# Cross attention of a decoder on one core: one slot table over all sequences, the next sequence's projections placed in the present one's

## Chip, cores, metric

One NeuronCore of a Trainium2 chip runs the whole program: TensorE, VectorE, ScalarE, GpSimd and SP (SyncE), each with its own instruction queue, and 16 DMA engines. The metric is device time of one execution in microseconds, lower is better.

## What is computed

Two decoder layers over x of 8 x 256 x 256, with a context of 8 x 1601 x 256. Each layer is attention, cross attention and a feed-forward part, each followed by a residual sum and a layer normalisation. The change lies in the cross attention of the first layer alone:

```python
q = (x @ Wq + bq).reshape(b, s, 16, 128)        # 256 rows, 16 heads
k = (ctx @ Wk + bk).reshape(b, se, 4, 128)      # 1601 rows, 4 key heads
v = (ctx @ Wv + bv).reshape(b, se, 4, 128)
q, k = rmsnorm(q, qn_w), rmsnorm(k, kn_w)       # over 128
scores = q @ k^T / sqrt(128) + attention_mask   # each key head serves 4 heads
out = softmax(scores) @ v
x = layernorm(x + out @ Wo)
```

## The kernel before

The kernel runs six stages one after the other, with a barrier of all engines between two: gated linear attention, **cross attention** (`cross_stage`, lines 526 to 1151), experts, rotary attention, memory attention, routed feed-forward. All 512-column PSUM banks are shared by the stages; there are eight.

Precision is kept by splitting each float32 operand into two float16 parts, hi and lo. A product is then three matmuls (hi hi, hi lo, lo hi: `PASSES`). ScalarE makes the hi part out of PSUM, VectorE subtracts it from the same bank to make the lo part, and only then is the bank free.

`cross_stage` loops over the eight sequences with hardware loops. For one sequence it does two things after each other.

**Projections.** The 1601 context rows are 13 tiles of 128 (the last has 65 rows). There are 21 normed units: 13 key tiles and 8 query units (two row tiles times four key heads, 512 columns each), in the order `units`. Of each unit TensorE makes the product (L776, six matmuls of 512 columns), VectorE adds the bias (L1065, into `raw`), ScalarE squares (L946), VectorE sums (L1092) and adds epsilon (L1095), GpSimd takes the power -1/2 (L724) and multiplies (L729, into `nrm`, two buffers), TensorE transposes four blocks (L798), ScalarE and VectorE make the hi and lo parts (L957 and L960, L1083 and L1086). With each key tile goes its value tile (L776 again, L949, L1099). The context itself must be split first, in four chunks, by ScalarE (L929) and VectorE (L1029); its parts lie in the buffer `pT_flat[0]`, which holds probabilities while heads run, so ScalarE waits for `mixed`, the end of the previous sequence's last mix. `raw`, `nrm` and `sq` borrow other buffers as well.

**Heads.** There are 32 (16 heads times two row tiles), in 16 pairs. A head's scores come in four chunks of 512, 512, 512 and 65 columns: three matmuls each (L810), which VectorE reads with the mask added and the maximum kept (L1042, into `sc`, three buffers). ScalarE takes the exponential in two pieces, 1024 and 577 columns (L966). The first eight tiles of the probabilities are split by GpSimd (L746 hi, L748 lo) and turned by two DMA transposes on SP's queue (L687, L691); the other five are turned by TensorE (L829), and split by ScalarE (L992) and VectorE (L1110). The product with the values for a pair (`mix`, L856) is 39 matmuls of 256 columns in eight parts. The reciprocal sums of a pair (L1118, L1119) are spread by two transposes (L839), VectorE divides (L1126), ScalarE and GpSimd split the result (L980, L736), and six matmuls of 256 columns multiply by Wo (`output`, L868).

The heads are written out as 4 slots each; in the slots of head n every engine's code places the scores of head n + 2, the exponential of n + 1, the turned probabilities of n, the mix of the pair before, the division and output of pairs further back. The order within an engine is fixed. The PSUM banks are three for scores, two (`TB`) for all transposes, two for mixes, one for outputs; in the projections two for products, two for values and the same `TB` for transposes.

After the last output VectorE makes the residual sum (L1146) and, during the next sequence's projections, the normalisation (L182 to L192, with GpSimd's L200). SP stores the rows.

At the start SP issues the loads of all weights (L665), biases, the first context, the mask (both row tiles, once for all sequences), the query bias and x. TensorE and ScalarE wait for the weights as a whole (`W_ALL`).

## Time and profile before

| | us |
|---|---|
| Median of 3 runs (3308.9 to 3315.35) | 3312.99 |
| Profiled execution, its own time | 3306.42 |
| Span of the profiled execution | 3304.7 |
| Mean granted TensorE clock in it | 0.954 |

| Engine | busy us | share of the span | instructions |
|---|---|---|---|
| TensorE | 2913.0 | 88% | 21844 |
| VectorE | 2385.2 | 72% | 7068 |
| ScalarE | 1801.4 | 55% | 4141 |
| GpSimd | 1770.9 | 54% | 1531 |

The cross stage runs from 152.9 us (its first load) to some 2180 us. The busy time of TensorE joins the modelled ends of its matmuls, which are longer than their spacing, so its share is no measure of what is left; the distance between starts is. Names of engines in rows: PE is TensorE and PEld its weight loads, DVE is VectorE, ACT is ScalarE, POOL is GpSimd, SPq the DMA queue of SP.

### The profile page before, as it was taken

What the parts mean: (1) busy time and instruction counts of PE and PEld (TensorE: products, weight loads), DVE (VectorE), ACT (ScalarE), POOL (GpSimd) and SP (SyncE); (2) the same over time, 40 slices, a digit from 0 to 9 for tenths busy, and PEclk for the clock granted to TensorE, in tenths of its full rate; (3) what the DMA queues carried; (4) which work ended last, traced back from release to release, by engine and by line L of the source; (5) the groups of instructions that cost most, each with busy time, mean ns of one, the idle gap of its engine ahead of it and who ended that gap; (6) DMA issues with size and microseconds to landing.
All of it is one profiled execution on the core that took longest, in us unless ns stands there. A gap on an engine that the chain in (4) does not pass through costs nothing. (4 is left out here: it accounts for less than half of the span.)

```text
span 3304.7 us, 70666 instructions
## 1 busy us (share of the span) xinstructions
PE 2913.0 (88%) x21844; PEld 2006.7 (61%) x21844; DVE 2385.2 (72%) x7068; ACT 1801.4 (55%) x4141; POOL 1770.9 (54%) x1531
## 2 busy tenths in 40 slices
PE   7679989989989989989989989959589989977989
PEld 6546746746756756756756756746356666665666
DVE  4487777777777777777777777746688888875646
ACT  5455545545545545545545545534276767765544
POOL 0056666666656656656656656610255555547720
PEclk9889999999999999999999999979799999998979
DMA  1225615615615625625625615620334444436510
GB/s 42 74 95 94 100 54 91 102 54 90 101 55 90 100 57 89 98 60 88 98 62 86 97 41 84 97 68 30 101 76 78 79 81 87 84 71 203 172 63 26
DMA packets 770206, 274.16 MB, mean 83 GB/s; under 512 B 714608, under 2 KB 762232, under 8 KB 768252
## 3 DMA queue, kind: packets, MB, share of 16 engines
q1 hardware_dynamic: 769790, 269.11, 41.2%
q8 instruction: 200, 3.28, 0.4%
q14 instruction: 216, 1.77, 0.2%
HBM read 80.27 MB, written 12.58 MB: 28 GB/s over the span
## 5 line engine op out<-in xcount | busy, mean ns | idle before, releaser
L1042 DVE CUSTOM_DVE_ANT_0 cross_sc_sb<-ps,cross_mask_sb 128x512 f32<-128x512 f32 (+1 forms) x1024 | 575.9, 572 | 156.2 <-PE ps L810 134.8
L966 ACT ACTIVATE cross_sc_sb<-cross_sc_sb,cross_nmx_sb 128x1024 f32<-128x1024 f32 (+1 forms) x512 | 493.9, 965 | 319.0 <-DVE cross_nmx_sb L1049 319.0
L856 PE MATMUL ps<-cross_pT_sb,cross_v_hi_sb 128*128 128x256 f16 (+1 forms) x3328 | 598.2, 273 | 20.7 <-DVE cross_pT_sb L1110 16.7
L856 PE MATMUL ps<-cross_pT_sb,cross_v_lo_sb 128*128 128x256 f16 (+1 forms) x1664 | 453.2, 272 | 0.0
L856 PEld LDWEIGHTS ps<-cross_pT_sb,cross_v_hi_sb 128*128 128x128 f16 (+1 forms) x3328 | 313.1, 100 | 122.6 <-DVE cross_pT_sb L1110 24.4
L1110 DVE TENSOR_TENSOR cross_pT_sb<-ps,cross_pT_sb 128x512 f16<-128x512 f32 (+1 forms) x512 | 249.4, 487 | 149.1 <-ACT cross_pT_sb L992 149.0
L810 PE MATMUL ps<-cross_kT_hi_sb,cross_qT_hi_sb 128*128 128x512 f16 (+1 forms) x1024 | 345.0, 338 | 9.9 <-DVE cross_mx_sb L1042 9.4
L746 POOL CAST cross_bq_sb<-cross_sc_sb 128x1024 f16<-128x1024 f32 x256 | 265.6, 1037 | 149.4 <-ACT cross_sc_sb L966 149.4
L810 PE MATMUL ps<-cross_kT_lo_sb,cross_qT_hi_sb 128*128 128x512 f16 (+1 forms) x1024 | 345.5, 337 | 0.0
L810 PE MATMUL ps<-cross_kT_hi_sb,cross_qT_lo_sb 128*128 128x512 f16 (+1 forms) x1024 | 343.3, 337 | 0.0
L992 ACT CAST cross_pT_sb<-ps 128x512 f16<-128x512 f32 (+1 forms) x512 | 212.7, 415 | 174.9 <-PE ps L829 174.7
L736 POOL TENSOR_TENSOR cross_raw_sb<-cross_oT_sb,cross_raw_sb 128x256 f16<-128x256 f32 x128 | 85.9, 671 | 367.3 <-ACT cross_raw_sb L980 367.3
L2262 ACT ACTIVATE rotary_sc_sb<-rotary_sc_sb,rotary_nm_sb 128x128 f32<-128x128 f32 (+1 forms) x512 | 228.1, 447 | 99.7 <-DVE rotary_nm_sb L2341 99.5
L946 ACT ACTIVATE cross_sc_sb<-cross_raw_sb 128x512 f32<-128x512 f32 (+1 forms) x168 | 105.9, 630 | 265.1 <-DVE cross_raw_sb L1065 265.1
L829 PE MATMUL ps<-ident,cross_sc_sb 128*128 128x128 f32 (+1 forms) x1280 | 229.6, 277 | 11.0 <-DVE cross_pT_sb L1110 6.3
L829 PEld LDWEIGHTS ps<-ident,cross_sc_sb 128*128 128x128 f32 (+1 forms) x1280 | 159.1, 140 | 111.9 <-DVE cross_pT_sb L1110 67.3
L2067 POOL TENSOR_TENSOR rotary_rot_sb<-rotary_byc_sb,rotary_bys_sb 128x512 f32<-128x512 f32 x80 | 102.8, 1285 | 208.6 <-DVE rotary_bys_sb L2331 208.6
L724 POOL TENSOR_TENSOR cross_rr_sb<-cross_msq_sb,neg_half 128x4 f32<-128x4 f32 x168 | 169.4, 1008 | 74.7 <-DVE cross_msq_sb L1095 52.3
L748 POOL TENSOR_TENSOR cross_xT_sb<-cross_sc_sb,cross_bq_sb 128x1024 f16<-128x1024 f32 x88 | 187.6, 2132 | 7.1
L748 POOL TENSOR_TENSOR cross_bq_sb<-cross_sc_sb,cross_bq_sb 128x1024 f16<-128x1024 f32 x88 | 187.6, 2131 | 7.1
L729 POOL TENSOR_TENSOR cross_sc_sb<-cross_raw_sb,cross_rr_sb 128x512 f32<-128x512 f32 (+1 forms) x168 | 179.2, 1066 | 15.6 <-PE ps L798 3.2
L776 PE MATMUL ps<-cross_wk_hi_sb,cross_pT_sb 128*128 128x512 f16 (+1 forms) x416 | 148.3, 398 | 37.8 <-DVE cross_pT_sb L1029 37.8
(404 smaller groups left out, 7811.5 us busy)
## 6 DMA issues: line engine op xcount, KB each, us to landing
cross_ctxT_sb<-ctxT SPq DMA_DIRECT2D x8, 1601.0 KB, 7.8
memory_c_in_sb<-ctxT SPq DMA_DIRECT2D x8, 1601.0 KB, 7.0
memory_v_in_sb<-ctx SPq DMA_DIRECT2D x8, 1536.0 KB
cross_bq_sb<-x_bq SPq DMA_DIRECT2D x8, 1024.0 KB, 4.9
cross_pT_sb<-cross_bq_sb SPq DMA_TRANSPOSE x344, 3.1
rows<-gla_xo_sb SPq DMA_DIRECT2D x8, 256.0 KB, 2.1
cross_xb_sb<-rows SPq DMA_DIRECT2D x8, 256.0 KB, 2.8
rows<-cross_xo_sb SPq DMA_DIRECT2D x8, 256.0 KB, 2.4
```

What stands on the lines that cost most here:

```text
L724: pool.tensor_tensor(rr[:, j % 3, :], msq[:, j % 2, :], k.neg_half[:, 0:NKV], ALU.pow)\
L729: pool.tensor_tensor(nrm[j % 2][0:m, :].rearrange("p (g d) -> p g d", g=NKV), raw[j % 3][0:m, :].rearrange("p (g d) -> p g d", g=NKV), rr[ ...
L746: pool.tensor_copy(hi, p).then_inc(split_hi, 1)
L748: pool.tensor_tensor(lo, p, hi, ALU.subtract).then_inc(split_lo, 1)
L810: last = pe.matmul(bank(SB[x % 3])[:, 0:w], qT[q][:, u, (n % G) * P:(n % G + 1) * P], kT[kk][:, g, e0:e0 + w], start=q + kk == 0, stop=q == 1)
L829: last = pe.transpose(t_bank(x)[0:rows[e], (e % G) * P:(e % G + 1) * P], sc[n % 3][:, e * P:e * P + rows[e]], ident[:])
L856: last = pe.matmul(bank(OB[m % 2])[:, 0:2 * P], v[vv][0:rows[e], e, g * HD:(g + 1) * HD], pT(m % 2, pp, e)[0:rows[e]].rearrange("p g s -> ...
L966: ins = act.activation(piece, piece, ACT.Exp, bias=nmx[:, n % 3:n % 3 + 1], accum_out=sums[:, n, part:part + 1])
L992: act.copy(pT_p[m % 2][0][0:r, G * j - DT:G * j - DT + ne, n % 2, :], t_bank(t_index[n, j])[0:r, 0:ne * P].rearrange("p (e s) -> p e s", e ...
L1042: dve.tensor_tensor_reduce(sc[n % 3][:, e0:e0 + w], bank(SB[x % 3])[:, 0:w], mask[:, st, e0:e0 + w], 1.0, -3.0e38, ALU.add, ALU.max, mx[:, ...
L1110: dve.tensor_tensor(lo, t_bank(t_index[n, j])[0:r, 0:ne * P].rearrange("p (e s) -> p e s", e=ne), hi, ALU.subtract).then_inc(t_dve, 1)
L2262: last = act.activation(part, part, ACT.Exp, bias=nm[:, m % 4, st:st + 1], scale=-1.0, accum_out=sums[:, n, st:st + 1])
```

## The change

`cross_stage` is written anew; the other stages are as before. No hardware loop is left in it. All events of all eight sequences are put in tables by slot number, and each engine walks through the same slots:

```python
BND = 24
PERIOD = HEADS * SLOTS - 2 * SLOTS + BND          # 144
base = lambda i: BND + PERIOD * i
V_SLOTS = (-11, -10, -9, -8, -7, -6, -5, -4, -2, 0, 2, 4, 6)
for i in range(B):
    h = base(i)
    for n in range(HEADS):
        for j in range(SLOTS):
            scores_at[h + SLOTS * (n - 2) + j] = (i, n, j)
            if j >= DJ:
                probs_at[h + SLOTS * n + j] = (i, n, j)
        for part in range(2):
            exp_at[h + SLOTS * (n - 1) + 2 * part] = (i, n, part)
        split_at[h + SLOTS * n - 3] = (i, n)
...
    for e in range(ET):
        t = h - BND + e
        key_at[t], raw_at[t + 1], sum_at[t + 2], scaled_at[t + 2], kturn_at[t + 4] = ((i, "k", e),) * 5
    for u in range(UNITS):
        t = h + 16 * u - 24 if u else h - 40 if i else h - 25
        lags = (1, 3, 7, 11) if u or i else (1, 2, 2, 4)
        query_at[t] = raw_at[t + lags[0]] = sum_at[t + lags[1]] = scaled_at[t + lags[2]] = \
            qturn_at[t + lags[3]] = (i, "q", u)
    for w, t in enumerate(V_SLOTS):
        v_at[h + t] = (i, mix_tiles[w])
```

A sequence starts every 144 slots. Counted from its slot 0 (`h`), the scores of its first heads stand from -8 on, those of its last head end at 119. The next sequence's keys are projected in slots 120 to 132 and transposed in 124 to 136, its values in 133 to 150; the last two mixes stand in 120 to 135. The next one's first query is projected in slot 104, its second in 136, the others one every 16 slots among its own heads. The first sequence's keys come with nothing beside them.

What differs in the operations:

- The context has buffers of its own (`ctx_p`), is loaded in four chunks into `c_in`, one every 16 slots, and is split by ScalarE (hi) and GpSimd (lo, two halves of 512 columns for each chunk), in place of ScalarE and VectorE:

```diff
-                    dve.tensor_tensor(ctx_p[1][:, :, e0:e0 + w], ctxT[:, :, e0:e0 + w], ctx_p[0][:, :, e0:e0 + w],
-                                      ALU.subtract).then_inc(ctx_ready, 1)
+                pool.wait_ge(ctx_hi, NC * (i - 1) + c + 1)
+                pool.tensor_tensor(ctx_p[1][:, dc, e0:e0 + w], c_in[:, dc, 0:w], ctx_p[0][:, dc, e0:e0 + w], ALU.subtract)\
+                    .then_inc(ctx_ready, 1)
```

- ScalarE's square carries the scale 1/sqrt(128), and epsilon is added by GpSimd instead of VectorE:

```diff
-                        dve.tensor_scalar(msq[0:m, j % 2, :], msq[0:m, j % 2, :], 1.0 / HD, RMS_EPS,
-                                          ALU.mult, ALU.add).then_inc(ms_ready, 1)
+                pool.tensor_scalar(rr[0:m, x % 4, :], msq[0:m, x % 4, :], RMS_EPS, None, ALU.add).then_inc(ms_made, 1)
+                pool.wait_ge(ms_made, x + 1)
```

- The four chunks of scores carry the running minimum of the negated scores from one to the next, so the reduction over four maxima (L1047) goes away; each chunk waits for the one before it:

```diff
-                    dve.tensor_tensor_reduce(sc[n % 3][:, e0:e0 + w], bank(SB[x % 3])[:, 0:w], mask[:, st, e0:e0 + w],
-                                             1.0, -3.0e38, ALU.add, ALU.max, mx[:, n % 3, c:c + 1])\
+                dve.tensor_tensor_reduce(sc[n % 3][:, e0:e0 + w], s_bank(x)[:, 0:w], mask[:, e0:e0 + w], -1.0,
+                                         3.0e38 if c == 0 else nm[:, n % 3, c - 1:c], ALU.add, ALU.min,
+                                         nm[:, n % 3, c:c + 1]).then_inc(s_read, 1)
```

- Keys and queries go through the three score banks (`s_order`), values, turned units and x through the two transposing banks (`t_order`). `raw` has four buffers (three in `sc[2]` for keys, one for queries), `sq` two, `nrm` two. `qT` holds two units instead of eight.
- The mask buffer holds one row tile and is loaded twice for each sequence (`load_mask`, eight chunks); the query bias holds one key head's 512 columns and is loaded before each of the eight units (`load_bq`). These loads and the context's stand in SP's queue ahead of the DMA transposes of their slot, each behind a wait for a reader:

```python
if 0 <= i < B and 53 <= h < 53 + NC:
    load_mask(i, 1, h - 53)
if 0 <= i < B - 1 and 117 <= h < 117 + NC:
    load_mask(i + 1, 0, h - 117)
if y < len(queries) and t in raw_at and raw_at[t] == queries[y - 1]:
    load_bq(y)
    y += 1
if t - 1 in split_at:
    turn_hi(*split_at[t - 1])
if t - 2 in split_at:
    turn_lo(*split_at[t - 2])
```

- At the start each weight has its own semaphore. The order of loads is x, the first query weights, small ones, the key weights, the first context in four chunks, the value weights, the mask, the rest; the weights are split in the slots 3 to 10, the keys' and first query's before them.
- The residual sum and the statistics stand in slot 141, the normalisation in place in slot 145.

## Rows read from the trace of the kernel before

**Rows 1.** The residual sum's tile, one line: durations, first and last start

```profile
L1146 DVE SCALAR_TENSOR_TENSOR cross_z_sb<-ps,cross_xr_sb x8: 691/692/693, 429.2 to 2173.4; 128x512 f32<-128x512 f32 x8
```

**Rows 2.** Windows, one sequence long: length, then PE, PEld, DVE, ACT, POOL, clock

```profile
928.00:1177.00 249.00, 230.91 (x1588) 153.34 (x1588) 189.06 (x543) 132.84 (x285) 156.82 (x124) 0.98 0.47 82
```

**Rows 3.** Timeline of PE inside a pair of heads: start, length, line

```profile
560.67 0.38 PE L856 MATMUL ps<-cross_pT_sb,cross_v_hi_sb 128*128 128x256 f16 x2
...
561.00 0.38 PE L810 MATMUL ps<-cross_kT_hi_sb,cross_qT_hi_sb 128*128 128x512 f16 x1
...
562.62 0.60 PE L829 MATMUL ps<-ident,cross_sc_sb 128*128 128x128 f32 x4
563.06 0.38 PE L856 MATMUL ps<-cross_pT_sb,cross_v_hi_sb 128*128 128x256 f16 x2
```

**Rows 4.** Timeline of PE: the same place of two pairs in succession

```profile
564.37 0.38 PE L810 MATMUL ps<-cross_kT_hi_sb,cross_qT_lo_sb 128*128 128x512 f16 x1
564.80 0.32 PE L829 MATMUL ps<-ident,cross_sc_sb 128*65 128x128 f32 x1
...
575.58 0.32 PE L829 MATMUL ps<-ident,cross_sc_sb 128*65 128x128 f32 x1
```

**Rows 5.** Timeline from one sequence to the next

```profile
427.04 0.27 PE L868 MATMUL ps<-cross_wo_hi_sb,cross_raw_sb 128*128 128x256 f16 x1
...
432.05 0.60 PE L776 MATMUL ps<-cross_wk_hi_sb,cross_pT_sb 128*128 128x512 f16 x1 [2.95 <-DVE cross_pT_sb L1029]
```

**Rows 6.** Windows of the step, the projections and the heads, columns of rows 2

```profile
425.00:434.00 9.00, 5.09 (x33) 3.09 (x31) 2.35 (x3) 1.83 (x3) 0.67 (x1) 0.78 0.03 9
434.00:491.00 57.00, 52.64 (x267) 27.32 (x266) 50.84 (x96) 29.14 (x52) 39.38 (x38) 0.97 0.11 39
491.00:674.00 183.00, 174.77 (x1294) 124.03 (x1292) 136.09 (x444) 102.03 (x230) 116.74 (x85) 0.98 0.60 99
```

**Rows 7.** Timeline of PE in the projections, every second transposed unit

```profile
469.20 0.63 PE L798 MATMUL ps<-ident,cross_sc_sb 128*128 128x128 f32 x4 [0.16 <-DVE cross_kT_lo_sb L1083]
...
474.31 0.63 PE L798 MATMUL ps<-ident,cross_sc_sb 128*128 128x128 f32 x4 [0.16 <-DVE cross_kT_lo_sb L1083]
```

**Rows 8.** Lines by shape, DVE, one sequence: busy, mean ns, idle before

```profile
L1042 DVE CUSTOM_DVE_ANT_0 cross_sc_sb<-ps,cross_mask_sb 128x512 f32<-128x512 f32 x96 | 65.2, 689 | 16.7 <-PE ps L810 14.2 <-issue 2.3
...
L1029 DVE TENSOR_TENSOR cross_pT_sb<-cross_ctxT_sb,cross_pT_sb 128x1024 f16<-128x1024 f32 x3 | 3.7, 1226 | 1.0 <-ACT cross_pT_sb L929 0.8 <-DVE cross_xo_sb L192 0.2
```

**Rows 9.** Lines by shape, POOL, whole span, columns of rows 8

```profile
L746 POOL CAST cross_bq_sb<-cross_sc_sb 128x1024 f16<-128x1024 f32 x256 | 265.6, 1037 | 149.4 <-ACT cross_sc_sb L966 149.4
L748 POOL TENSOR_TENSOR cross_xT_sb<-cross_sc_sb,cross_bq_sb 128x1024 f16<-128x1024 f32 x88 | 187.6, 2132 | 7.1
...
L729 POOL TENSOR_TENSOR cross_sc_sb<-cross_raw_sb,cross_rr_sb 128x512 f32<-128x512 f32 x160 | 170.9, 1068 | 15.0 <-PE ps L798 3.2
...
L724 POOL TENSOR_TENSOR cross_rr_sb<-cross_msq_sb,neg_half 128x4 f32<-128x4 f32 x168 | 169.4, 1008 | 74.7 <-DVE cross_msq_sb L1095 52.3 <-PE ps L798 20.9
...
L736 POOL TENSOR_TENSOR cross_raw_sb<-cross_oT_sb,cross_raw_sb 128x256 f16<-128x256 f32 x128 | 85.9, 671 | 367.3 <-ACT cross_raw_sb L980 367.3
...
L1654 POOL TENSOR_SCALAR memory_any_sb<-memory_nm_sb 128x1 f32<-128x1 f32 x16 | 3.8, 236 | 10.5 <-ACT memory_sc_sb L1777 9.3
```

**Rows 10.** The sums' tile, 560 to 590 us: ns min/median/max, first, last

```profile
L1118 DVE TENSOR_TENSOR cross_rsum_sb<-cross_sums_sb x3: 981/984/986, 566.6 to 588.2; 128x2 f32<-128x2 f32 x3
L1119 DVE RECIPROCAL cross_rsum_sb<-cross_rsum_sb x3: 166/166/167, 567.6 to 589.2; 128x2 f32<-128x2 f32 x3
```

**Rows 11.** Timeline of the stage's start: first load, first projection

```profile
152.87 0.38 SPq L665 DMA_DIRECT2D cross_sc_sb<-x_wk  x1
...
187.33 0.61 PE L776 MATMUL ps<-cross_wk_hi_sb,cross_pT_sb 128*128 128x512 f16 x1 [7.51 <-DVE cross_pT_sb L1029]
```

**Rows 12.** DMA issues: number, KB each, us from issue to landing

```profile
cross_sc_sb<-x_wk SPq DMA_DIRECT2D x1, 512.0 KB, 3.7
...
cross_xb_sb<-rows SPq DMA_DIRECT2D x8, 256.0 KB, 2.8
```

More of the change, by code:

```diff
@@ L545, in cross_stage @@
     HEADS = UNITS * G
[L546 to L571 removed]
+    PAIRS = HEADS // 2
+    SLOTS = (ET + G - 1) // G
+    N = NKV * HD
     DJ = 2
@@ new lines, in cross_stage @@
+    slots = range(FIRST, LAST)
+    s_order, t_order = [], []
+    for t in slots:
+        for table in (probs_at, kturn_at, spread_at, v_at, qturn_at, xturn_at):
+            if t in table:
+                t_order.append(("probs" if table is probs_at else "r" if table is spread_at else "v" if table is v_at
+                                else "x" if table is xturn_at else "turn", table[t]))
+        for table in (scores_at, key_at, query_at):
+            if t in table:
+                s_order.append(table[t])
@@ new lines, in bank_read, with score_bank, product @@
+            def bank_read(x):
+                if x >= 2:
+                    if t_order[x - 2][0] == "r":
+                        pe.wait_ge(t_act, x - 1)
+                    else:
+                        pe.wait_ge(t_dve, d_count[x - 2])
+            def score_bank(what):
+                x = s_index[what]
+                if x >= 3:
+                    pe.wait_ge(s_read, x - 2)
+                return s_bank(x)
+            def product(out, left, right, m, l0, r0):
+                for dc in range(DC):
+                    for lp, rp in PASSES:
+                        last = pe.matmul(out[0:m, :], left[lp][:, dc, l0:l0 + m], right[rp][:, dc, r0:r0 + N],
+                                         start=dc + lp + rp == 0, stop=dc == DC - 1 and lp == 1)
+                return last
@@ new lines, in value, with turn @@
+            def value(i, e):
+                x = t_index["v", (i, e)]
+                pe.wait_ge(w_ready, w_index["v"] + 1)
+                bank_read(x)
+                product(t_bank(x), ctx_p, wv_p, rows[e], e * P, 0).then_inc(t_ps, 1)
+            def turn(what):
+                y, x = u_index[what], t_index["turn", what]
+                m = rows[what[2]] if what[1] == "k" else P
+                pe.wait_ge(nrm_ready, y + 1)
+                bank_read(x)
+                for g in range(NKV):
+                    last = pe.transpose(t_bank(x)[:, g * P:g * P + m], nrm[y % 2][0:m, g * P:(g + 1) * P],
+                                        ident[0:m, 0:m])
+                last.then_inc(t_ps, 1)
@@ new lines, in value_bias @@
+            def value_bias():
+                pe.wait_ge(bv_ready, 1)
+                for x in range(2):
+                    pe.wait_ge(w_loaded["o", x], 16)
+                    for h in range(NH // 2 * x, NH // 2 * (x + 1)):
+                        last = pe.matmul(ps[:, YB, 0:D], bv_b[:, h // G, :], wo_in[x][:, h % (NH // 2), :],
+                                         start=h == 0, stop=h == NH - 1)
+                last.then_inc(bias_ps, 1)
+            for t in slots:
+                if t in probs_at:
+                    turn_probs(*probs_at[t])
+                if t in kturn_at:
+                    turn(kturn_at[t])
+                if t in mix_at:
+                    mix(*mix_at[t])
+                if t in spread_at:
+                    spread(*spread_at[t])
+                if t in v_at:
+                    value(*v_at[t])
+                if t in qturn_at:
+                    turn(qturn_at[t])
+                if t in xturn_at:
+                    turn_x(xturn_at[t])
+                if t in scores_at:
+                    scores(*scores_at[t])
+                if t in key_at:
+                    key(key_at[t])
+                if t in query_at:
+                    query(query_at[t])
+                if t in out_at:
+                    output(*out_at[t])
+                if t == 14:
+                    value_bias()
```

1124 lines of the change are left out of this document (605 added, 519 removed).

## The prediction

> **What bounds the kernel now.** I read the views in the order of the rows. The span is 3304.7 us and the profiled execution took 3306.4 us (the table). The change touches one stage of six, the cross attention. Its eight residual sums lie between 429.2 and 2173.4 us, which is (2173.4 - 429.2) / 7 = 249.2 us for one sequence, eight sums, seven distances [rows 1]. In such a stretch TensorE is busy for 230.9 of 249 us, VectorE for 189, ScalarE for 133, GpSimd for 157 [rows 2]. TensorE's ends are modelled, so its real need comes from the spacing of starts.
>
> Where nothing waits, six 512-column products and three 256-column ones take 561.00 to 562.62, three 256-column ones take 560.67 to 561.00, and four transposes take 562.62 to 563.06 [rows 3]. That is 0.215, 0.11 and 0.11 us each. A sequence issues 1588 matmuls [rows 2]; by the code 492 are wide (126 + 78 projections, 288 scores), 720 have 256 columns (624 mixes, 96 outputs), 280 are transposes and 96 are scores of 65 columns (0.027 us by proportion). The sum is 105.8 + 79.2 + 30.8 + 2.6 = 218.4 us. So **30.8 us of each sequence are waits**, although the engine looks 93% busy. They lie in three places:
>
> - The heads. A pair of heads takes 575.58 - 564.80 = 10.78 us [rows 4] and needs 18 x 0.215 + 6 x 0.027 + 57 x 0.11 = 10.30. It loses 0.48, visible at 564.37 to 564.80 (0.43 for a product of 0.215), where a transpose waits until VectorE has taken the low part out of one of two PSUM banks. Over 15 pairs that is 7.2 us.
> - The step from one sequence to the next. The last output product of the steady chain starts at 427.04, the first projection at 432.05, behind VectorE's split of the context (2.95 us idle before it) [rows 5], and the granted clock of 425 to 434 is 0.78 [rows 6]: part of it runs at the 1.2 GHz level, before and after an idle engine. That is some 5 us, plus about as much at the low clock.
> - The projections. A query and a key unit together take 474.31 - 469.20 = 5.11 us [rows 7]; TensorE needs 18 x 0.215 + 8 x 0.11 = 4.75. From 434 to 491 us VectorE is busy for 50.84 of 57 us, 89% [rows 6], with operations of 0.69 us each on a whole bank [rows 8]: here it sets the pace. The rest of the 30.8 us is the filling of the pipeline after it.
>
> **The change part by part.** Slots of the four score chunks of a head are numbered over all sequences; a sequence gets 144, of which the last 24 belong already to the next one's keys.
>
> *Nothing of TensorE's work goes away*: the same 1588 matmuls, 218.4 us. It is the floor. The pair structure of the heads is kept slot by slot, so I keep its 7.2 us.
>
> *The queries* (eight units of 1.3 us product and 0.44 us transposes) go one to each 16 slots. VectorE is busy 136 of 183 us among the heads [rows 6] and gets three operations of about 0.7 more in four heads, so this costs TensorE its own time and little else. I take 1 us of new waits in a sequence, between 0 and 5 (the 0.48 of a pair, for ten pairs).
>
> *The keys* go into slots 120 to 132. TensorE has in slots 120 to 135: 13 keys 16.8, 12 turned units 5.3, the mixes of two pairs 8.6, transposes of probabilities and sums 1.5, three outputs 2.0, three values 3.9, in all 38.1 us. VectorE has 43 whole-bank operations of 0.69 and some 4 us of small ones: 34 us. GpSimd has 13 keys, each with a new small addition, a power of 1.008 and a multiplication of 1.068 [rows 9]. The small addition is not in the cross stage before; a row of another stage has 0.236 us for 128x1 [rows 9], bounds 0.17 (VectorE's small reciprocal [rows 10]) and 1.0 (as the power). With three hand-overs of 0.05 a key is 2.5 us, 32.2 in all; one head's split (1.037 + 2.132: 3.2) and three low parts of 0.671 [rows 9] make 37.4 us. An in-order engine that sets the pace reached 89% [rows 6]: 42 us, so **3.9 us of waits**, between 0 and 9 (each key also waiting for the transpose of the one two before it, which frees the buffer).
>
> *The values* go to slots 133 to 150, through the two banks that also turn the probabilities. Slots 136 to 151 give TensorE scores 8.1, ten values 12.9, a query 1.3, turns and transposes 2.0, an output 0.7: 25.0 us. VectorE has 28 whole-bank operations (19.3) and about 6 us of small ones, normalisation included: 25.3, at 89% 28.4 us. So **3.4 us of waits**, between 0 and 6.
>
> *The context's split.* ScalarE's half goes among the heads, where ScalarE is busy for 102 of 183 us [rows 6]. VectorE's half, 1.226 for 128x1024 [rows 8], moves to GpSimd, where the same subtraction takes 2.132 [rows 9]: some 7 us in a sequence, into an engine that is busy for 117 of 183 us among the heads [rows 6]. Cover: free GpSimd time; if it were gone, the split probabilities would be late for the mixes. The Trainium skill's page "GPSIMD Engine Reference" (section 4.1, Engine selection) advises VectorE for elementwise work, since GpSimd takes about twice as long with two inputs. The two rows agree with that (a factor of 1.74), and by that rule the move is a loss of 3 us of engine time, yet the sum is the same as long as GpSimd is not the last.
>
> *A shared resource.* The addition of two pairs of sums, 128x2, takes VectorE 0.984 us (median), the reciprocal on the same shape 0.166 [rows 10], in a stretch that GpSimd fills with two-input subtractions of 2.13 us [rows 9]. This operation stays, with its 0.8 us. The Trainium skill's page "SBUF — State Buffer" describes such a lock between a VectorE operation with two SBUF inputs and a GpSimd operation that reads SBUF; the row agrees. By that page moving the context's subtraction changes who holds the ports, which I count at nothing in the sum.
>
> *New loads.* SP's queue gets, for each sequence, eight mask chunks, eight query biases of 256 KB and four context chunks of which each waits for a reader, in front of the probabilities' transposes. The mask of the second half must land within about four slots (5.4 us); a like load of 256 KB lands in 2.8 us [rows 12]. I take 0.5 us, between 0 and 4.
>
> The filling of the heads' pipeline, the clock at its low level and the wait for the context go away. The period becomes 218.4 + 7.2 + 3.9 + 3.4 + 1.5 = **234.4 us, 14.8 less; seven times, 103 us**.
>
> *The start.* The queue's first weight load is issued at 152.87 and the first projection starts at 187.33 [rows 11]; the first 512 KB land after 3.7 us [rows 12]. Before, all weights, context and biases must land and be split. After, the key weights are the ninth load, with 1.25 MB ahead (about 3 us), then three splits: I take the first key at 165 (160 to 172). Then nothing runs beside the first keys; VectorE has 38 whole-bank operations, 12 us of weight and context splits and 16 us of the rest, 54.6 us, at 89% 61 us up to slot 24, so 226. Slots 24 to 120 of that sequence then need 218.4 - 38.1 - 14.2 (slots 136 to 143) + 7.2 = 173.3: slot 120 at 399. Before, the same place is 12.6 us of work ahead of 427.04 [rows 5], at 414.5. Gain **15 us**, between 0 and 28. The tail of the last sequence is the same work.
>
> Sum: 103 + 15 = 118; 3306.4 - 118 = 3188. The median of the runs shown is 3313.0, 6.6 above the profiled execution, so the forecast is **3195 us**.
>
> **The rivals.**
>
> *The boundary is bound by its small engines.* GpSimd's chain for a key waits for TensorE's transpose each time (3.1 us instead of 2.5) and VectorE falls behind with values: waits of 9 + 6 instead of 7.3, the period 242. For it: three engines have 34 to 38 us each in the same 16 slots. Against it: four raw buffers and four slots between product and turn. Gain 7 x 7.1 + 10 = 60: 3253. Chance 0.2 for 3225 to 3262.
>
> *Everything packs.* The small operations fit and no more than the 7.2 us remain: period 226 to 229, gain 141 to 160 with the start: 3153 to 3172. For it: no engine has more work than TensorE. Against it: VectorE was only 89% busy where it set the pace. Chance 0.17 for under 3175.
>
> *Slower than before: SP's queue.* Some 19 loads of a sequence wait for DVE or GpSimd in front of two transposes each. If each held them for one slot (1.35 us) and the mixes waited for all of it, that is 25.7 us a sequence, 11 more than is gained: about 3313 + 7 x 11 - 15 = 3375. It decides from 0.8 us per load on. Against it: transposes are due six slots after the split, and now no mix waits long for a DMA. Chance 0.04.
>
> *It does not do what it says.* The keys stand in 16 slots that hold no scores, so these are not within heads; and if an in-order wait there stops TensorE as the old start did, the gain is only the start's 15 us and the low clock. 3275 to 3306: chance 0.05, about 0.02 of it within 0.2%.
>
> **How the numbers follow.** The forecast's case, 3175 to 3225, has 0.54. The range leaves out most of the packed case's lower end and the last two: **3152 to 3258**. A measurement here tells 0.2% (6.6 us) from no change. Faster: 0.54 + 0.2 + 0.17 + 0.03 = 0.94; same 0.02; slower 0.04.
>
> **What would show it.** The spacing of the residual sums should be 234 us (229 to 242). The spacing of pairs in the heads should stay at 10.8 us, and 1.7 more where a query is inside. In the stretch of the keys, TensorE's waits should name GpSimd's multiplication, some 4 us; in the stretch of the first scores they should name VectorE's low parts. The granted clock should be above 0.98 throughout and the first key at 160 to 172 us. I am wrong if pairs take over 11.2 us, if mixes wait for DMA, or if waits for GpSimd exceed 9 us a sequence.

## The result, and the profile after

| kernel | median, us | runs | profiled execution, span |
|---|---|---|---|
| before | 3312.6 | 4 (3308.9 to 3315.4) | 3306.4, 3304.7 |
| changed | 3276.2 | 4 (3269.7 to 3280.9) | 3275.05, 3273.3 |

The ratio is 0.989, with a 95% interval of 0.987 to 0.9909: 1.1% faster, where 3.6% was forecast. 3276 lies outside the range of 3152 to 3258.

The residual sums of the changed kernel are the first reading (tile view; count, min/median/max of one in ns, first and last start). They answer to [rows 1].

```profile
L1269 DVE SCALAR_TENSOR_TENSOR cross_z_sb<-ps,cross_xb_sb x4: 684/684/687, 476.5 to 1939.4; 128x512 f32<-128x512 f32 x4
L1269 DVE SCALAR_TENSOR_TENSOR cross_z_sb<-ps,cross_xr_sb x4: 687/687/690, 720.6 to 2138.2; 128x512 f32<-128x512 f32 x4
```

From 476.5 to 1939.4 are six sequences: 243.8 us each, against 249.2 before and 234.4 forecast. The last comes at 2138.2 instead of 2173.4, 35.2 us sooner. Of that 1.7 us lie in the stage ahead (first load at 151.19 instead of 152.87), and what follows the last sum, where nothing is edited but the tail of this stage, took 1135.1 us instead of 1131.3, so that the span gained 31.4. The first key product of the second sequence (slot 120) starts at 418.2; forecast was 399, and before the same place was at 414.5 by the prediction's working. So the miss has two parts: 7 x 9.4 = 66 us in the period and 19 us at the start, 85 of the 87 us between 3275.05 and the 3188 of the sum.

A period can be cut in three at starts on TensorE: the first key product (slot 120), the first scores of the next sequence (slot 136), the scores sixteen slots further (slot 152), and the next period's first key product. In the second period of the changed kernel:

```profile
662.32 0.38 PE L879 MATMUL ps<-cross_wk_hi_sb,cross_ctx_hi_sb 128*128 128x512 f16 x1
...
709.09 0.38 PE L936 MATMUL ps<-cross_kT_hi_sb,cross_qT_hi_sb 128*128 128x512 f16 x1
...
741.90 0.38 PE L936 MATMUL ps<-cross_kT_hi_sb,cross_qT_hi_sb 128*128 128x512 f16 x1
...
907.06 0.38 PE L879 MATMUL ps<-cross_wk_hi_sb,cross_ctx_hi_sb 128*128 128x512 f16 x1
```

Means of six periods, in us (the forecast's terms put together the same way, its 0.5 for loads with the values; its slots begin a little ahead of these starts, by an estimate from the products between them less than 1 us, and the residual sums cut the period elsewhere, so that a mean can differ by 0.1):

| kernel | keys | values, first scores | heads | period |
|---|---|---|---|---|
| forecast | 42.0 | 28.9 | 163.5 | 234.4 |
| changed | 46.8 | 31.8 | 165.2 | 243.8 |
| e1, below | 46.7 | 27.9 | 165.2 | 239.8 |
| e2, below | 42.9 | 30.8 | 165.2 | 238.9 |
| e3, below | 42.4 | 31.9 | 165.2 | 239.5 |
| e5, below | 42.2 | 27.7 | 165.3 | 235.2 |

The 9.4 us are thus 4.8 in the keys, 2.9 in the values and first scores, and 1.7 in the heads. In the changed kernel the keys took 46.8 us in every period and the heads 165.1 to 165.4, but the values' stretch 30.2 to 32.8. So a difference of under 1 us between two periods' means says nothing unless the keys or the heads show it.

The next view is busy time by stretch (us of PE, PEld, DVE, ACT, POOL with counts; granted clock; DMA share; GB/s): a whole sequence, its first 30 us of heads, the rest of the heads, the keys, and the first 72 us of the stage.

```profile
477.00:720.00 243.00, 226.32 (x1585) 152.50 (x1584) 174.09 (x484) 133.48 (x284) 167.38 (x153) 0.99 0.51 95
725.00:755.00 30.00, 25.54 (x148) 15.16 (x147) 22.36 (x62) 15.55 (x32) 16.72 (x13) 0.89 0.50 110
755.00:907.00 152.00, 146.90 (x1106) 105.50 (x1104) 109.11 (x341) 89.85 (x198) 110.94 (x92) 1.00 0.66 116
907.00:952.00 45.00, 39.72 (x255) 25.11 (x253) 29.78 (x54) 20.75 (x40) 35.52 (x45) 1.00 0.22 32
170.00:242.00 72.00, 55.24 (x265) 29.55 (x263) 50.29 (x82) 34.96 (x54) 42.23 (x46) 0.95 0.16 52
```

TensorE has its 1588 matmuls as before [rows 2] (a few records are missing). The low clock has not gone: 0.89 in the 30 us behind the boundary. TensorE's waits in one period, 720.6 to 965.4 (waits view: us in total, times, longest):

```profile
PE ps L945 <- DVE cross_pT_sb L1219: 7.2, 9, 2.7
PE ps L912 <- POOL cross_xo_sb L810: 2.3, 4, 0.9
PE ps L912 <- POOL cross_nrm_sb L810: 1.6, 2, 1.1
PE ps L972 <- DVE cross_pT_sb L1219: 1.4, 1, 1.4
PE ps L954 <- DVE cross_pT_sb L1219: 1.3, 1, 1.3
PE ps L936 <- DVE cross_nm_sb L1239: 1.1, 1, 1.1
```

No wait names a DMA, so SP's queue is out. The waits for GpSimd's multiplication are 3.9 us, as forecast, though their stretch is 4.8 us longer than forecast. The largest single wait, 2.7 us, is for VectorE, at the third slot of the next sequence's heads. Here it is, in the timelines of PE, DVE and POOL (start, duration, engine, line; in brackets the idle time before and who ended it):

```profile
730.78 0.45 PE L945 MATMUL ps<-ident,cross_sc_sb 128*65 128x128 f32 x1 [2.73 <-DVE cross_pT_sb L1219]
731.38 1.09 PE L912 MATMUL ps<-ident,cross_xo_sb 128*128 128x128 f32 x4
...
732.44 0.62 PE L879 MATMUL ps<-cross_wv_hi_sb,cross_ctx_hi_sb 128*128 128x512 f16 x1
732.85 0.63 PE L879 MATMUL ps<-cross_wv_lo_sb,cross_ctx_hi_sb 128*128 128x512 f16 x1
...
727.12 2.91 DVE L1288 TENSOR_SCALAR cross_z_sb<-cross_z_sb,cross_mv_sb,cross_rstd_sb 128x256 f32<-128x256 f32 x2
729.96 0.68 DVE L1219 TENSOR_TENSOR cross_pT_sb<-ps,cross_pT_sb 128x512 f16<-128x512 f32 x1
...
727.76 2.13 POOL L828 TENSOR_TENSOR cross_stage_sb<-cross_sc_sb,cross_stage_sb 128x1024 f16<-128x1024 f32 x1
```

VectorE's normalisation of the finished sequence (L1288, two operations) takes 2.91 us and ends at 730.03, just behind the end of GpSimd's split at 729.89. The low part for which TensorE waits (L1219, 729.96) stands behind it in VectorE's queue. Afterwards two wide products start 0.41 us apart, not 0.215 [rows 3]: the 1.2 GHz level, with a granted clock of 0.50 from 731 to 737 us. At that level six us hold some 3 us of work (an estimate from the two spacings), but part of it is made up, as later waits get shorter; e1 below shows what it costs in the end.

The start. DVE and POOL during the first keys, then TensorE behind the last of them:

```profile
178.46 1.22 DVE L1301 SCALAR_TENSOR_TENSOR cross_wv_lo_sb<-cross_sc_sb,cross_wv_hi_sb 128x1024 f16<-128x1024 f32 x1
...
178.46 1.32 POOL L803 TENSOR_SCALAR cross_rr_sb<-cross_msq_sb 128x4 f32<-128x4 f32 x1
...
189.03 0.23 POOL L803 TENSOR_SCALAR cross_rr_sb<-cross_msq_sb 128x4 f32<-128x4 f32 x1
...
215.48 3.62 PE L1002 MATMUL ps<-cross_pT_sb,cross_spread_sb 128*128 128x256 f32 x16
218.93 3.62 PE L1002 MATMUL ps<-cross_stage_sb,cross_spread_sb 128*128 128x256 f32 x16
```

A small addition of 0.23 us lasts 1.32 when VectorE splits a weight at the same moment, and the 32 products of the values' bias (L1002) stand for 6.9 us on TensorE's path, behind the keys. In the kernel before they (L760) stood ahead of the first projection at 187.33 [rows 11], which waited for the context's split anyway:

```profile
171.29 5.07 PE L760 MATMUL ps<-cross_kT_hi_sb,cross_raw_sb 128*128 128x256 f32 x16 [25.59 <-DVEq L1012]
```

### The profile page after: what moved, and what is told of

It reads as the page before. It is cut to its first block and busy times, and to the rows that moved or that the text cites. A ratio compares the mean times of both kernels' runs of the same rounds, so it can differ in the third digit from the quotient of the medians.

```text
span 3273.3 us, 65076 instructions
## 1 busy us (share of the span) xinstructions
PE 2894.6 (88%) x21844; PEld 2004.9 (61%) x21844; DVE 2269.9 (69%) x6618; ACT 1805.4 (55%) x4143; POOL 1863.6 (57%) x1755
## 5 line engine op out<-in xcount | busy, mean ns | idle before, releaser
L972 PE MATMUL ps<-cross_pT_sb,cross_v_sb 128*128 128x256 f16 (+1 forms) x4992 | 708.8, 273 | 12.6 <-DVE cross_pT_sb L1219 11.4
L972 PEld LDWEIGHTS ps<-cross_pT_sb,cross_v_sb 128*128 128x128 f16 (+1 forms) x4992 | 472.7, 98 | 127.8 <-DVE cross_pT_sb L1219 15.0
L826 POOL CAST cross_stage_sb<-cross_sc_sb 128x1024 f16<-128x1024 f32 x256 | 265.7, 1038 | 461.8 <-ACT cross_sc_sb L1096 461.6
L1239 DVE CUSTOM_DVE_ANT_0 cross_sc_sb<-ps,cross_mask_sb,cross_nm_sb 128x512 f32<-128x512 f32 (+1 forms) x768 | 453.5, 590 | 106.6 <-PE ps L936 104.9
L828 POOL TENSOR_TENSOR cross_stage_sb<-cross_sc_sb,cross_stage_sb 128x1024 f16<-128x1024 f32 x176 | 375.4, 2133 | 14.2
L1219 DVE TENSOR_TENSOR cross_pT_sb<-ps,cross_pT_sb 128x512 f16<-128x512 f32 (+1 forms) x512 | 249.5, 487 | 158.1 <-ACT cross_pT_sb L1079 151.2
L1239 DVE CUSTOM_DVE_ANT_0 cross_sc_sb<-ps,cross_mask_sb 128x512 f32<-128x512 f32 x256 | 176.7, 690 | 50.0 <-PE ps L936 43.4
L805 POOL TENSOR_TENSOR cross_rr_sb<-cross_rr_sb,neg_half 128x4 f32<-128x4 f32 x168 | 173.8, 1034 | 14.0
L828 POOL TENSOR_TENSOR cross_z_sb<-cross_sc_sb,cross_stage_sb 128x1024 f16<-128x1024 f32 x80 | 170.7, 2133 | 6.5
L2539 DVE CUSTOM_DVE_ANT_0 rotary_sc_sb<-ps,rotary_cm_sb 128x128 f32<-128x128 f32 (+1 forms) x512 | 161.1, 352 | 6.8 <-PE ps L2372 5.9
L2544 DVE SCALAR_TENSOR_TENSOR rotary_pT_lo_sb<-ps,rotary_pT_hi_sb 128x384 f16<-128x384 f32 x256 | 141.3, 552 | 19.3 <-ACT rotary_pT_hi_sb L2468 18.8
```

Of the source, the lines that this page charges most:

```text
L805: pool.tensor_tensor(rr[0:m, x % 4, :], rr[0:m, x % 4, :], k.neg_half[0:m, 0:NKV], ALU.pow)\
L826: pool.tensor_copy(hi, p).then_inc(split_hi, 1)
L828: pool.tensor_tensor(lo, p, hi, ALU.subtract).then_inc(split_lo, 1)
L972: last = pe.matmul(ps[:, OB[m % 2], 0:2 * P], v[vv][0:rows[e], e, g * HD:(g + 1) * HD], pT(m % 2, pp, e)[0:rows[e]].rearrange("p g s -> p ...
L1219: dve.tensor_tensor(lo, t_bank(x)[0:r, 0:ne * P].rearrange("p (e s) -> p e s", e=ne), hi, ALU.subtract)\
L1239: dve.tensor_tensor_reduce(sc[n % 3][:, e0:e0 + w], s_bank(x)[:, 0:w], mask[:, e0:e0 + w], -1.0, 3.0e38 if c == 0 else nm[:, n % 3, c - 1: ...
```

## The experiments

Every kernel starts from the changed one; times are medians. The before kernel, run beside them, had 3307.3, 3310.6 and 3311.1 us in the three groups. For the period, six distances of residual sums are taken, as above. The time behind the last residual sum, which no edit reaches but for its first few us, was between 1127.3 and 1139.7 us in the profiled executions, so prices of a few us are read inside the stage.

**One move each, at the boundary.**

e1_late:

```diff
-                if h == 1 and 1 <= i <= B:
+                if h == 4 and 1 <= i <= B:
                     normalised(i - 1)
```

(the same for SP's `store`, and the slots end four later)

> The changed kernel with one move: VectorE's normalisation of the finished sequence (and SyncE's store of it) three slots later, from the slot in which GpSimd splits head 1 of the next sequence to the slot after that split is over. Theory A (the two engines lock each other out of a shared port: the 2.91 us normalisation beside GpSimd's subtraction, and the 2.9 us wait and the low clock that follow it on TensorE): the normalisation takes about 0.75 us in all, the wait of 2.7 us at the third slot of the heads and the 1.2 GHz stretch behind it go, 4 to 6 us per boundary, 28 to 42 us in all: 3234 to 3248. Theory B (VectorE is simply full in these slots, whatever stands there; the normalisation only moves its load three slots on): the same wait comes back three slots later, period 243 to 244, 3270 to 3281.

Measured: 3247.7, ratio 0.9813 (0.9795 to 0.9832); period (1920.6 - 481.6) / 6 = 239.8. The normalisation and TensorE's largest waits, 721.6 to 961.4:

```profile
734.07 0.73 DVE L1288 TENSOR_SCALAR cross_z_sb<-cross_z_sb,cross_mv_sb,cross_rstd_sb 128x256 f32<-128x256 f32 x2
```

```profile
PE ps L945 <- DVE cross_pT_sb L1219: 4.8, 9, 0.7
PE ps L912 <- POOL cross_xo_sb L810: 2.3, 4, 0.9
PE ps L912 <- POOL cross_nrm_sb L810: 1.6, 2, 1.1
```

2.91 us became 0.73, the long wait is gone, and nothing of it came back later. The gain lies in the values' stretch alone, which is now 27.9 us in every period instead of 30.2 to 32.8. Of 4.0 us per sequence, 2.4 are this wait; most of the rest, up to 1.6, goes with the clock (0.89 became 1.00 in the same 30 us, as in the combined run below). Theory A holds, at its lower end: VectorE was not full, it was held up.

e2_sum_first and e3_turn_later:

```diff
                 if t in raw_at:
                     raw_rows(raw_at[t])
+                if t in sum_at:
+                    sum_squares(sum_at[t])
                 if t in probs_at:
...
-                if t in sum_at:
-                    sum_squares(sum_at[t])
```

```diff
-            key_at[t], raw_at[t + 1], sum_at[t + 2], scaled_at[t + 2], kturn_at[t + 4] = ((i, "k", e),) * 5
+            key_at[t], raw_at[t + 1], sum_at[t + 2], scaled_at[t + 2], kturn_at[t + 5] = ((i, "k", e),) * 5
```

> The changed kernel with one move: on VectorE the sum of squares of a key stands right behind the biased copy, ahead of the low part of an earlier key's turn, so that GpSimd gets its input without waiting for TensorE and ScalarE. Theory A (the key stretch is a loop of waits: turn, high part, low part, sum, power, multiplication): the waits of TensorE on GpSimd's multiplication fall from 7.5 to about 3 us per sequence, 25 to 35 us in all: 3241 to 3251. Theory B (GpSimd's own work sets the pace: 0.23 + 1.03 + 1.04 us per key with its hand-overs is 2.5 us): within 5 us of the changed kernel, 3270 to 3281, and the wait falls on the same multiplication. The first key stretch, beside the weight splits, should stay at 3.5 us per key by B, and fall to 3.0 by A.

> The changed kernel with one number changed: a key's turn five slots behind its projection instead of four. Theory A (latency: the chain of a key is too long for its four slots, but each engine has room): the waits on the multiplication shrink by a slot's length once per stretch and then the engines run ahead, 3 to 6 us per sequence, 3235 to 3255. Theory B (a rate: GpSimd needs 2.5 us for each of 13 keys, more than TensorE's slots): one slot of slack is used up after the first keys, at most 1.5 us per sequence, 3264 to 3276.

Measured: 3242.6, ratio 0.98 (0.9784 to 0.9817), period 238.9; and 3243.3, ratio 0.9801 (0.9784 to 0.9817), period 239.6. TensorE's waits in one period of e2:

```profile
PE ps L945 <- DVE cross_pT_sb L1219: 7.2, 9, 2.7
PE ps L879 <- DVE cross_v_sb L1211: 1.5, 2, 1.3
PE ps L972 <- DVE cross_pT_sb L1219: 1.4, 1, 1.4
...
PE ps L912 <- POOL cross_xo_sb L810: 0.2, 1, 0.2
```

3.9 us of waits for the multiplication became 0.2, and in e3 none is left. The keys' stretch fell from 46.8 us to 42.9 and 42.4. GpSimd has all its work as before, so its rate did not bind, and theory B falls in both. What bound is a loop, seen in the key stretch of the changed kernel (DVE, then POOL):

```profile
923.12 0.69 DVE L1219 TENSOR_TENSOR cross_pT_sb<-ps,cross_pT_sb 128x512 f16<-128x512 f32 x1 [0.94 <-ACT cross_pT_sb L1079]
923.72 0.68 DVE L1196 TENSOR_TENSOR cross_kT_lo_sb<-ps,cross_kT_hi_sb 128x512 f16<-128x512 f32 x1
924.32 0.67 DVE L1187 TENSOR_REDUCE cross_msq_sb<-cross_sq_sb 128x4 f32<-128x512 f32 x1
...
925.08 0.23 POOL L803 TENSOR_SCALAR cross_rr_sb<-cross_msq_sb 128x4 f32<-128x4 f32 x1 [1.27 <-DVE cross_msq_sb L1187]
```

VectorE waits for ScalarE, does two low parts, and only then the sum for which GpSimd has stood idle for 1.27 us. The low part of the key in turn waits for a turn that GpSimd's multiplication released. Either cut opens the loop. The first sequence's key stretch did not gain: TensorE's waits on the multiplication there stay at 15.0 us in e2 against 15.5, so this part of theory A missed, and what binds there is another thing (see the start, below).

e5_all_three, the three moves together:

> The changed kernel with the three moves that helped one by one: the normalisation three slots later, the sum of squares ahead of the low part, and the keys' turn at five slots. Alone they gave periods of 239.8, 238.9 and 239.6 us against 243.8. Theory A (the sum's place and the turn's lag cure one and the same loop of the key stretch, in which a key's chain is longer than its four slots): they do not add, period 243.8 - 4.0 - 4.9 = 234.9 or up to 1 less, 3208 to 3218. Theory B (they cure two different waits, one of order and one of latency): they add, 243.8 - 4.0 - 4.9 - 4.2 = 230.7, 3180 to 3192.

Measured: 3217.3, ratio 0.9721 (0.9702 to 0.9741), period (1886.3 - 475.8) / 6 = 235.1. Theory A had 234.9: e2 and e3 cure one loop, e1 another thing. The keys then take 42.2 us, hardly less than with e3 alone, and the values and first scores 27.7. One sequence of it, and the 30 us behind the boundary:

```profile
711.10:946.10 235.00, 224.27 (x1590) 153.00 (x1588) 171.44 (x486) 133.34 (x284) 168.28 (x154) 1.00 0.56 98
716.00:746.00 30.00, 27.70 (x188) 17.90 (x188) 23.49 (x71) 18.54 (x39) 21.09 (x17) 1.00 0.59 125
```

The same engines do the same work in 8.7 us less, and the clock is full over the whole sequence.

**The query's place in the heads.**

e4_query_later, e6_query_two_later (11 becomes 12, 13) and e12_query_sooner (9, on top of e11 below):

```diff
-            lags = (1, 3, 7, 11) if u or i else (1, 2, 2, 4)
+            lags = (1, 3, 7, 12) if u or i else (1, 2, 2, 4)
```

> The changed kernel with one number changed: a query's turn twelve slots behind its projection instead of eleven, so that VectorE's low part of the query does not stand ahead of the low part of the odd head's first probabilities. Theory A (VectorE's order: that low part waits 0.7 us for ScalarE in each second pair, and TensorE's mix waits 0.75 to 0.9 us there against 0.45 in pairs without a query): 0.3 us x 7 queries = 2 us per sequence, 16 us in all: 3258 to 3264. Theory B (the query only adds work, wherever it stands): within 3 us of the changed kernel.

> The changed kernel with one number changed: a query's turn thirteen slots behind its projection, in a slot that has no turn of probabilities (eleven and twelve both fall where VectorE carries low parts of probabilities, narrow maxima or the division). Theory A (a query's low part on VectorE delays whatever stands behind it in its slot, and only a slot with room hides it; at twelve it delayed the division instead of the maxima): the wait in query pairs falls from 0.8 us to the 0.45 of pairs without a query, 2 us per sequence, 3255 to 3265. Theory B (VectorE's load in these pairs is the limit, the place does not matter): within 4 us of the changed kernel, 3272 to 3280.

> The same as the run before it in this group (three moves and the spread bias) and a query's turn nine slots behind its projection instead of eleven: a slot without a turn of probabilities, as in the run at thirteen, but with no spread of the sums two turns behind it in the same pair of banks. Theory A (thirteen lost because the spread of the sums had to wait for the query's low part in the bank two turns back; the idea of a free slot was right): the query pairs fall from 0.8 to about 0.5 us of waits, 2 us per sequence, 3194 to 3200. Theory B (the low part of the query costs VectorE's queue its 0.75 us wherever it stands): 3208 to 3216. Theory C (GpSimd's scaling starts at seven slots and takes 2.3 us, so the turn waits for it): 0.5 to 1 us more per query, 3235 to 3265.

Measured: e4 3277.4 (0.9911, 0.9894 to 0.9927), period 243.5; e6 3320.5 (1.0029, 1.0016 to 1.0042), period 249.1; e12 3365.8 (1.0168, 1.0138 to 1.0198), period (2019.8 - 490.3) / 6 = 254.9 against 235.1 without the edit. None is better. In the changed kernel a pair with a query reads so (DVE, ACT, PE):

```profile
806.50 0.75 DVE L1199 SCALAR_TENSOR_TENSOR cross_qT_lo_sb<-ps,cross_qk_w_sb,cross_qT_hi_sb 128x512 f16<-128x512 f32 x1 [0.30 <-ACT cross_qT_hi_sb L1049]
...
807.67 1.15 ACT L1096 ACTIVATE cross_sc_sb<-cross_sc_sb,cross_nmx_sb 128x1024 f32<-128x1024 f32 x1 [1.21 <-DVE cross_nmx_sb L1244]
...
798.82 0.29 PE L945 MATMUL ps<-ident,cross_sc_sb 128*65 128x128 f32 x1
810.56 0.30 PE L945 MATMUL ps<-ident,cross_sc_sb 128*65 128x128 f32 x1 [0.65 <-DVE cross_pT_sb L1219]
822.57 0.29 PE L945 MATMUL ps<-ident,cross_sc_sb 128*65 128x128 f32 x1
```

The low part of the query delays the maxima, these ScalarE's exponential by 1.21 us, and this the high part that TensorE's pair needs. At 12 TensorE's waits on L1219 rise from 7.2 to 8.3 us a period and the heads take 166.3 us instead of 165.2, so theory A of e4 falls. The total did not show it, since the values' stretch happened to be 1.3 us shorter. That the low part now delays the division was read from the order and not tested. At 13 the heads take 170.2 us, and both theories of e6 missed: the low part waits 1.06 us for ScalarE itself, and the spread of the sums meets it in its bank:

```profile
800.44 0.41 PE L954 MATMUL ps<-ident,cross_rsum_sb 128*128 128x128 f32 x2 [0.33 <-DVE cross_qT_lo_sb L1199]
802.47 0.30 PE L945 MATMUL ps<-ident,cross_sc_sb 128*65 128x128 f32 x1 [0.98 <-DVE cross_pT_sb L1219]
```

At 9, theory C, and more than it priced (3235 to 3265): TensorE reaches the turn before GpSimd has scaled, and the wait costs more than its own length (e12, PE, then one stretch):

```profile
828.16 0.66 PE L912 MATMUL ps<-ident,cross_nrm_sb 128*128 128x128 f32 x4 [2.05 <-POOL cross_nrm_sb L810]
...
828.98 0.63 PE L936 MATMUL ps<-cross_kT_lo_sb,cross_qT_hi_sb 128*128 128x512 f16 x1
829.41 0.63 PE L936 MATMUL ps<-cross_kT_hi_sb,cross_qT_lo_sb 128*128 128x512 f16 x1
...
832.40 0.38 PE L936 MATMUL ps<-cross_kT_hi_sb,cross_qT_hi_sb 128*128 128x512 f16 x1
```

```profile
827.00:833.00 6.00, 4.84 (x23) 3.31 (x24) 1.59 (x4) 1.48 (x3) 4.15 (x3) 0.72 0.51 98
```

Behind 2.05 us of idle TensorE the products start 0.43 us apart for about 3 us, then at 0.22 again: 19.8 us a period for eight such turns, 2.5 us each. The eight waits are 15.1 us in the waits view, 1.9 us each. So the place matters more than the work, and theory B of e4, by which it would not matter, falls too, although e4's own time agreed with it.

**Parts undone.**

e7_addition_back, e10_context_low_back:

```diff
-                pool.tensor_scalar(rr[0:m, x % 4, :], msq[0:m, x % 4, :], RMS_EPS, None, ALU.add).then_inc(ms_made, 1)
...
+                dve.wait_ge(sum_made, x + 1)
+                dve.tensor_scalar(rr[0:m, x % 4, :], msq[0:m, x % 4, :], RMS_EPS, None, ALU.add)\
+                   .then_inc(ms_made, 1)
```

```diff
-                pool.wait_ge(ctx_hi, NC * (i - 1) + c + 1)
-                pool.tensor_tensor(ctx_p[1][:, dc, e0:e0 + w], c_in[:, dc, 0:w], ctx_p[0][:, dc, e0:e0 + w], ALU.subtract)\
+                dve.wait_ge(ctx_hi, NC * (i - 1) + c + 1)
+                dve.tensor_tensor(ctx_p[1][:, dc, e0:e0 + w], c_in[:, dc, 0:w], ctx_p[0][:, dc, e0:e0 + w], ALU.subtract)\
```

(in e7 VectorE's sum also waits for GpSimd's multiplication four units back, since the sums' buffer is now written by VectorE)

> The changed kernel with one part of the change undone: the small addition ahead of the power is on VectorE again, where it stood before, right behind the sum of squares. In the trace it takes GpSimd 0.23 us, but 1.14 to 1.32 us where VectorE runs a split of two SBUF operands at that moment (the first key stretch). Theory A (the chain of a key is what binds): GpSimd's part of it falls from 2.5 to 2.2 us and VectorE's rises by about 0.2, the key stretches gain 1 to 2 us each and the start 3 to 6: 3254 to 3268. Theory B (VectorE's queue binds, every instruction more on it counts): 13 keys and 8 queries x 0.2 us more, 2 to 4 us per sequence lost, 3290 to 3305.

> The changed kernel with one part undone: the low part of the next context's split (eight subtractions a sequence) is VectorE's again, in the same slots among the heads, instead of GpSimd's. Theory A (the prediction's: the work fits anywhere among the heads, GpSimd is never last there): period within 1 us of 243.8, 3268 to 3283. Theory B (VectorE's order binds in the pairs: what is put into its queue delays the low part of the odd head; and two SBUF operands beside GpSimd's subtraction make it 2 us long): six of eight pairs of slots lose 0.5 to 1.5 us each, period 247 to 252, 3300 to 3335.

Measured: e7 3274.6 (0.9895, 0.9874 to 0.9915), period (1944.8 - 483.2) / 6 = 243.6; e10 3284.8 (0.9926, 0.9897 to 0.9955), period 245.0. The addition's place is worth nothing in sum: the keys gain 0.7 us a period (46.1) and the heads lose 0.6 (165.8). Both theories of e7 missed. The context's low part on VectorE costs 1.6 us a period in the heads (166.8); TensorE's waits on L1219 are 8.6 against 7.2. Both theories of e10 missed, from either side: VectorE's queue does bind, but weakly, and moving this work to GpSimd was a small gain.

**The start.**

e8_split_one_operand (the low parts of six weights are left out, a scaled copy stands in their place) and e9_bias_spread:

```diff
-                dve.scalar_tensor_tensor(t_[1][:, a, b], w, WSCALE, t_[0][:, a, b], ALU.mult, ALU.subtract)\
-                   .then_inc(w_ready, 1)
+                if what in ("k", ("q", 0)):
+                    dve.scalar_tensor_tensor(t_[1][:, a, b], w, WSCALE, t_[0][:, a, b], ALU.mult, ALU.subtract)\
+                       .then_inc(w_ready, 1)
+                else:
+                    dve.tensor_scalar(t_[1][:, a, b], w, WSCALE / 4096, None, ALU.mult).then_inc(w_ready, 1)
```

```diff
-                if t == 14:
-                    value_bias()
+                if 5 <= t < 13:
+                    value_bias(t - 5)
```

> The changed kernel with work left out: for six of the eight weight parts (all but the keys' and the first queries') the low part is not the remainder of the split but a scaled copy of the weight, one operand instead of two. It is a price for the start alone. Theory A (the start was mis-sized because the six splits of two SBUF operands, 1.23 and 2.29 us each, both fill VectorE's queue between the keys and hold GpSimd up at the same time): a key slot falls from 3.5 to about 2.8 us, the first scores' slot from 239 to about 230 us, 7 to 12 us in all and nothing per period: 3264 to 3269. Theory B (transfers and ScalarE's high parts set the start): within 3 us of the changed kernel.

> The changed kernel with one move at the start: the 32 products that make the bias of the values (128x256 in four-byte numbers, 6.9 us in one block at 215.5 to 222.4 us, in slot 14 behind the last key) are issued four at a time in slots 5 to 12, between the keys, where TensorE waits 1.1 to 2.2 us in each slot for GpSimd's multiplication. Before the change they ran while TensorE waited for weights anyway; their 6.9 us on the path stand in no term of the prediction. Theory A (they are on the path behind the keys and fit into the waits between them): the first turn of probabilities comes 5 to 7 us sooner after the first key, 3269 to 3272, nothing per period. Theory B (VectorE or GpSimd is late after the keys, so that the same time comes back as waits on values and scores): within 2 us of the changed kernel.

Measured: 3268.3 (0.987, 0.9852 to 0.9889) and 3266.4 (0.9869, 0.984 to 0.9898). From the first key product to slot 120 of the same sequence the changed kernel takes 418.2 - 168.6 = 249.7 us, e8 245.4, e9 244.9. So the splits cost 4.3 us beyond a scaled copy, and 4.8 of the bias' 6.9 us were on the path. Both theories A have the cause right; by these distances their gains, 7 to 12 and 5 to 7 us, are a little high. The medians fell by 7.9 and 9.8 us; what goes beyond the distances is scatter of the parts that neither edit reaches. In e8 even the copy holds GpSimd up (DVE, POOL); the undisturbed power takes 1.03:

```profile
200.98 1.23 DVE L1305 TENSOR_SCALAR cross_wo_lo_sb<-cross_stage_sb 128x2048 f16<-128x2048 f32 x1 [1.28 <-ACT cross_wo_hi_sb L1127]
...
200.63 1.61 POOL L805 TENSOR_TENSOR cross_rr_sb<-cross_rr_sb,neg_half 128x4 f32<-128x4 f32 x1
```

e11_three_and_bias, e5 with e9:

> The three moves of the combined run (normalisation three slots later, sum first, keys' turn at five slots) and the bias products spread over slots 5 to 12. By the sum of the parts: 3217 and 5 to 7 us less, 3210 to 3213; if the keys' waits at the start have moved to VectorE's low part with the later turn, the products still fit into them.

Measured: 3210.6, ratio 0.9694 (0.9665 to 0.9723), 3.1% faster than before and 2.0% faster than the changed kernel. It has the lowest time of all, though its interval overlaps with that of e5. The start, 243.1 us against 248.5 in e5, shows the bias' gain once more.

## Why the prediction was wrong, point by point

- **No work goes away, floor 218.4 us; the pairs keep their 7.2 us.** Right. Two pairs take 822.57 - 798.82 = 23.75 us against 2 x 10.78 + 1.73 = 23.3.
- **The queries, 1 us.** Nearly: the heads take 165.2 us instead of 163.5. The moves to 9, 12 and 13 slots showed that the place matters more than the work. What makes up the 1.7 us was not taken apart.
- **The keys, 3.9 us, on GpSimd's multiplication. A step that failed, and the largest of the period.** The wait was 3.9 us and named that line, but this agreement is luck: the term was priced as GpSimd's load at 89%, and the stretch was 4.8 us longer than forecast, since VectorE's low parts were late too (L954, 1.3) and short waits do not show in that view. The cause was misread. e3 gave back 4.4 us and e2 3.9 with no work taken away: it was latency in a loop of four engines.
- **The values and first scores, 3.4 us. A step that failed.** The term was VectorE's load, and counted the normalisation as one of its small ones at its undisturbed time, and the shared resource "at nothing in the sum". The normalisation met GpSimd's split: 2.7 us of wait, and the clock that "goes away" came back. The stretch took 2.9 us more than forecast; e1 took 3.9 us off it and 28 us off the whole.
- **The start, 15 us of gain. A step that failed.** It was 4 us of loss. The first key came at 168.6, 3.6 us after the value taken but within 160 to 172 (170 to 177 in the experiments). Up to the scores of slot 24 (240.2) it took some 71 us instead of 61: the 32 bias products, formerly in a stretch in which TensorE waited for weights, were in no term (e9: 4.8 us), and GpSimd, held up by the splits, was not costed here at all (e8: 4.3 us). The slots 24 to 120 took 178 us instead of 173. These 5 us and the late first key were not taken apart.
- **Loads of mask and biases, 0.5 us.** Right as far as the traces tell: no mix waited for a DMA.

The forecast's period of 234.4 is what e5 reaches (235.1), with three moves and no work removed. The sum of loads was a good estimate of what the engines can do, not of what this order does. The likelier rival (period 242, 3253) named the right mechanism for the keys, each waiting for a transpose, with too small a price. Its term for the start, 10 us of gain, missed as well. The measured time falls into the band of another rival, *It does not do what it says* (3275 to 3306), but by coincidence: that one had no gain in the period and 15 us at the start, and it was 5.4 us a period and a loss at the start. The packing rival's sum is wrong in itself: periods of 226 to 229 give 7 x 20.2 to 23.2 = 141 to 162 us without the start's 15.

On the shared port: the Trainium skill's page "SBUF — State Buffer" (section Who interferes with whom) says that a VectorE operation in a two-port mode, which `tensor_scalar` can enter, or one with two SBUF inputs beside a GpSimd operation that reads SBUF, keeps GpSimd out or is kept out for a whole instruction, and that issue order decides which of them blocks. The rows of L1288 beside L828 and L803 beside L1301 agree. Those of L805 beside L1305 agree that the two collide, but not on the order: GpSimd's power started 0.35 us ahead of the copy and was the one that grew, from 1.03 to 1.61 us, while the copy kept its 1.23; the measurement stands. The prediction drew on that page for the addition of the sums, and did not ask which other operations the new order would bring together.

## What to carry to other kernels

When work is moved into another stretch, a sum of loads gives a bound. To forecast the time, write down for each in-order queue what stands ahead of the instruction that another engine waits for, and follow the loop that comes back. List which VectorE operations on SBUF will now run beside a GpSimd operation; moving one by three slots was worth 0.9%. When a view of waits agrees with a forecast, compare the length of the stretch as well: here the wait was 3.9 us as forecast, and the stretch 4.8 us too long. What a prologue hid in a wait for weights must be costed again when the wait is used for something else.

## What the runs showed of the hardware

- A wait of TensorE can cost more than its length. After 2.05 us of idleness, products of 512 columns started 0.43 us apart for about 3 us (e12), and 0.41 to 0.43 after 2.73 us (changed kernel). After the 0.65 us at 810.56 and the 1.43 us before 741.57 they did not.
- What such a wait costs varies: with it, the values' stretch took 30.2 to 32.8 us in one execution; without it (e1), 27.9 us in every period.
- GpSimd's addition on 128x4 took 0.23 us alone and 1.32 beside VectorE's split; VectorE's two operations on 128x256 took 0.73 us alone and 2.91 beside GpSimd's subtraction. In these two pairs the one that grew started with the other or after it and ended behind its end, by 0.10 and 0.14 us. In e8 it was the earlier one that grew: the power started 0.35 us ahead of the copy and ended with it, at 202.2.
